# A mixture-of-experts layer after attention: the first expert product computed transposed, its weights loaded from HBM for each tile

## The chip, the cores and the metric

One core of one Trainium2 chip runs the whole kernel. The metric is the device time of one execution in microseconds (us), lower is better.

## The reference

One transformer layer on x of shape (4, 1024, 128), all in float32: attention with 16 heads of width 8, then a feed-forward layer with 8 experts, of which each token uses one. The part that the change touches is the second:

```
x = x + attention(layernorm(x))                     # 16 heads, rotary tables, softmax
n = layernorm(x)
expert_id = argmax(n @ wr + br)                     # one of E = 8 for each token
h = gelu(n @ w1[e] + b1[e])                         # (128 -> 512)
y = h @ w2[e] + b2[e]                               # (512 -> 128)
x = x + y of the token's own expert
```

w1 has shape (8, 128, 512), b1 (8, 512), w2 (8, 512, 128), b2 (8, 128).

## The kernel before

The kernel has four stages, one behind the other, each a block in which every engine has its own list of instructions. Semaphores order them. `project_inputs` makes the queries, keys and values. `attend` computes the attention, for 16 groups of a batch and four heads, and stores the context in HBM as `ctx_raw`.

`route` goes through the four batches in halves of 512 tokens. For each half TensorE turns the raw context (`raw`, loaded from `ctx_raw`, line 668; the turning is line 975), VectorE divides by the softmax sums (lines 822 and 827), TensorE multiplies by wo (line 990), VectorE adds the residual and normalizes (lines 837 to 844), TensorE computes the router's scores, and VectorE picks the expert and the token's slot. GpSimd scatters the rows into `sorted_rows` in HBM, in which each expert has a stretch of its own. At the stage's start SP issues the loads of all expert weights into SBUF (line 775, in the order w1, w2, b1, b2). w1 and b1 take 16 KB per partition each, b1 being spread to all 128 partitions. Behind them on SP come the raw loads of the second to fourth batch (line 668). Each of these waits until TensorE has turned the half that its buffer held. At the end VectorE writes down for each of 40 tiles its first row in `sorted_rows` (`row0`) and its expert (`expert`).

`expert_ffn` (line 1048) handles the 40 tiles (NSLOT) of 128 rows, one tile per step. The tiles run through a pipeline: step s takes tile s in, does the first product (UP) of tile s - 1, turns the hidden activations (TURN) of tile s - 2 and does the second product (DOWN) of tile s - 3. Two turns of four steps are written out, eight more turns are a loop at run time, and three steps drain it. The work of a tile:

- SP reads `row0` (lines 1128 and 1135) and loads `row_in` (the normalized row, line 1132), and for the DOWN tile `row_res` (the residual and the token's number, line 1139). Line 1138 waits, ahead of row_res, until the tile of four steps before has been stored.
- TensorE turns `row_in` (line 1237). ScalarE copies it to `x_t` (line 1208).
- TensorE multiplies x_t, as the stationary operand, by the expert's w1 of 512 columns (line 1229). The result has the tokens on the partitions. The expert's number is a register that TensorE's queue reads from `expert` (line 1121).
- VectorE adds the bias (line 1175), ScalarE applies gelu (line 1215), TensorE turns the four blocks of the result (line 1245), and VectorE copies them to `hid_t` (line 1183).
- TensorE multiplies each of the four blocks of hid_t by its block of w2 (line 1255).
- VectorE adds b2 and the residual (lines 1188 and 1195), and GpSimd scatters the result to `out` (line 1158).

PSUM tiles and pre, hid and hid_t have two buffers each; row_in, row_res, x_t and final have four. The profile calls w1_sb and w2_sb both w_sb, and b1_sb and b2_sb both b_sb.

Of the kernel before, what the change touches and what calls it, by code (L numbers as in the profile page):

```python
# [16 lines left out]
B, S, D = 4, 1024, 128  # L17
H, HD = 16, 8
E, F = 8, 512
EPS = 1e-5  # L20
P = 128
TILES = S // P
FC = F // P
# [19 lines left out]
BUFS = 4  # L43
# [14 lines left out]

def attention_ffn(nc, x, wq_t, wk_t, wv_t, wo_t, rope, ident, wr, br, w1, b1, w2, b2, tie, before, spare, plan, tokens, out):

# [8 lines left out]
    with ExitStack() as ctx:  # L69
# [15 lines left out]
        with ExitStack() as of_attention:  # L85
            def stack(name, n):
# [17 lines left out]

        w1_sb = sb("w1_sb", [P, E, F])
        w2_sb = sb("w2_sb", [P, E, FC, D])
        b1_sb = sb("b1_sb", [P, E, F])
        b2_sb = sb("b2_sb", [P, E, D])
        weights = ((w1_sb, w1.rearrange("e h f -> h e f")), (w2_sb, w2.rearrange("e (c p) h -> p e c h", p=P)),
                   (b1_sb, b1.rearrange("(o e) f -> o e f", o=1).to_broadcast([P, E, F])),  # L110
                   (b2_sb, b2.rearrange("(o e) f -> o e f", o=1).to_broadcast([P, E, D])))
        route(nc, x_all, ident_sb, ctx_raw, raw, raw_in, [tile for tile, _ in route_inputs], sorted_rows, weights, row0, expert)
        expert_ffn(nc, ident_sb, w1_sb, w2_sb, b1_sb, b2_sb, sorted_rows, row0, expert, out)


# [931 lines left out]

def expert_ffn(nc, ident_sb, w1_sb, w2_sb, b1_sb, b2_sb, sorted_rows, row0, expert, out):

# [3 lines left out]

    UP, TURN, DOWN = 1, 2, 3
    with ExitStack() as ctx:
# [11 lines left out]
        x_t = [sb(f"x_t{p}", [P, P]) for p in range(BUFS)]  # L1067
        pre = [sb(f"pre{p}", [P, F]) for p in range(2)]
        hid = [sb(f"hid{p}", [P, F]) for p in range(2)]
        hid_t = [sb(f"hid_t{p}", [P, FC, P]) for p in range(2)]  # L1070
        base = [sb(f"base{p}", [P, D]) for p in range(2)]
        final = [sb(f"final{p}", [P, D]) for p in range(BUFS)]
        gate_pool = sb("gate_pool4", [P, 2])
        xt_ps = [ps(f"xt4_ps{p}", [P, F]) for p in range(2)]
        h_ps = [ps(f"h_ps{p}", [P, F]) for p in range(2)]
        ht_ps = [ps(f"ht_ps{p}", [P, FC, P]) for p in range(2)]
        y_ps = [ps(f"y_ps{p}", [P, F]) for p in range(2)]

        gate_set = sem("gate_set4")
        gated = sem("gated4")  # L1080
        in_loaded = [sem(f"in_loaded{p}") for p in range(BUFS)]
        res_loaded = [sem(f"res_loaded{p}") for p in range(BUFS)]
        xt_done = sem("xt4_done")
# [3 lines left out]
        hid_ready = sem("hid_ready")  # L1087
        ht_ready = sem("ht_ready")
        ht_copied = sem("ht_copied")
        y_ready = sem("y_ready")  # L1090
# [32 lines left out]
        @block.sync  # L1123
        def _(sp):
            def step(turn, s):
                t, p, use = tile(turn, s, 0)
                if exists(turn, t):
                    first = sp.value_load(row0[0:1, bass.ds(t, 1)], min_val=0, max_val=E * CAP)  # L1128
                    if beyond(t, BUFS):

                        sp.wait_ge(xt_done, t - BUFS + 1)
                    sp.dma_start(row_in[p][:], sorted_rows[bass.ds(first, P), 0:D]).then_inc(in_loaded[p], 16)
                t, p, use = tile(turn, s, DOWN)
                if exists(turn, t):
                    first = sp.value_load(row0[0:1, bass.ds(t, 1)], min_val=0, max_val=E * CAP)
                    if beyond(t, BUFS):

                        sp.wait_ge(stored[p], 16 * use)
                    sp.dma_start(row_res[p][:], sorted_rows[bass.ds(first, P), D:ROW]).then_inc(res_loaded[p], 16)

            steps(sp, step)
# [24 lines left out]
        def _(dve):  # L1166
            def step(turn, s):
                t, p, use = tile(turn, s, UP)
                if exists(turn, t):
                    e = expert_of(dve, t)  # L1170
                    dve.wait_ge(h_ready, t + 1)
                    if beyond(t, 2):

                        dve.wait_ge(hid_ready, t - 1)
                    nc.vector.tensor_tensor(pre[p % 2][:], h_ps[p % 2][:], b1_sb[:, bass.ds(e, 1), :].rearrange("p o f -> p (o f)"),  # L1175
                                            ALU.add).then_inc(pre_ready, 1)
                t, p, use = tile(turn, s, TURN)
                if exists(turn, t):
                    dve.wait_ge(ht_ready, t + 1)
                    if beyond(t, 2):  # L1180

                        dve.wait_ge(y_ready, t - 1)
                    nc.vector.tensor_copy(hid_t[p % 2][:], ht_ps[p % 2][:]).then_inc(ht_copied, 1)  # L1183
                t, p, use = tile(turn, s, DOWN)
# [15 lines left out]
        def _(act):  # L1200
            def step(turn, s):
# [8 lines left out]
                if exists(turn, t):  # L1210
                    act.wait_ge(pre_ready, t + 1)
                    if beyond(t, 2):

                        act.wait_ge(ht_ready, t - 1)
                    nc.scalar.activation(hid[p % 2][:], pre[p % 2][:], ACT.Gelu).then_inc(hid_ready, 1)  # L1215
# [4 lines left out]
        def _(pe):  # L1220
            def step(turn, s):
                t, p, use = tile(turn, s, UP)
                if exists(turn, t):
                    e = expert_of(pe, t)
                    pe.wait_ge(xt_copied, t + 1)
                    if beyond(t, 2):

                        pe.wait_ge(pre_ready, t - 1)
                    nc.tensor.matmul(h_ps[p % 2][:], x_t[p][:], w1_sb[:, bass.ds(e, 1), :].rearrange("p o f -> p (o f)"),  # L1229
                                     start=True, stop=True).then_inc(h_ready, 1)  # L1230
                t, p, use = tile(turn, s, 0)
                if exists(turn, t):
# [4 lines left out]
                    nc.tensor.transpose(xt_ps[p % 2][:, 0:P], row_in[p][:], ident_sb[:]).then_inc(xt_done, 1)  # L1237
                t, p, use = tile(turn, s, TURN)
                if exists(turn, t):
                    pe.wait_ge(hid_ready, t + 1)  # L1240
                    if beyond(t, 2):

                        pe.wait_ge(ht_copied, t - 1)
                    for f in range(FC):
                        last = nc.tensor.transpose(ht_ps[p % 2][:, f, :], hid[p % 2][:, f * P:(f + 1) * P], ident_sb[:])  # L1245
                    last.then_inc(ht_ready, 1)
                t, p, use = tile(turn, s, DOWN)
                if exists(turn, t):
                    e = expert_of(pe, t)
                    pe.wait_ge(ht_copied, t + 1)  # L1250
                    if beyond(t, 2):

                        pe.wait_ge(final_ready, t - 1)
                    for f in range(FC):
                        last = nc.tensor.matmul(y_ps[p % 2][:, 0:D], hid_t[p % 2][:, f, :],  # L1255
                                                w2_sb[:, bass.ds(e, 1), f, :].rearrange("p o d -> p (o d)"),
                                                start=(f == 0), stop=(f == FC - 1))
                    last.then_inc(y_ready, 1)
# [64 lines left out]
```

## Time and profile before

| What | us |
|---|---|
| median of 3 runs | 1037.68 |
| lowest, highest | 1031.65, 1037.88 |
| the profiled execution | 1033.67 |
| its span, first to last instruction | 1030.7 |

In the profile a row of a timeline gives the start and the time taken in us, the engine, the line of the kernel, the operation, and what is written from what. An engine's name with a q (SPq, DVEq) is its queue, where registers, waits and DMA issues are handled; such instructions are not counted as busy. PE is TensorE's matmuls and PEld its loads of the stationary operand, DVE is VectorE, ACT ScalarE, POOL GpSimd. Square brackets hold the idle time ahead of an instruction and what ended it. A float32 product or turning of one block leaves one or two matmul records.

### The profile page before, as it was taken

The numbers are of one execution on the slowest core, as the hardware profiler recorded it, in microseconds if no ns is written. First come the engines' busy times: TensorE is split into PE (matmuls) and PEld (weight loads), VectorE is DVE, ScalarE is ACT, GpSimd is POOL, SyncE is SP. The second block draws the span as 40 slices with busy tenths as digits, with TensorE's granted clock in tenths as the row PEclk, the third lists the DMA queues.
The fourth block names the chain that finished last, engine by engine and source line by source line (L and its number), as shares of the span: only waits on it lengthen the run. The fifth ranks groups of instructions, "written<-read, shape, count | busy, mean of one in ns | idle before, by whom it ended". The sixth has DMA issues, their size and how long they took to land. (4 is left out here: it accounts for less than half of the span.)

```text
span 1030.7 us, 20019 instructions
## 1 busy us (share of the span) xinstructions
PE 898.4 (87%) x5185; PEld 297.0 (29%) x5186; DVE 795.6 (77%) x1174; ACT 635.9 (62%) x1212; POOL 153.5 (15%) x274
## 2 busy tenths in 40 slices
PE   4735899999999999999999999999987487369996
PEld 2410122222222222222222222222214476236664
DVE  6929799999999999999999999999901466636664
ACT  1220488888888888888888888888884011023331
POOL 4650000000000000000000000000000143314444
PEclk9765699999999999999999999999997666579999
DMA  4555132241332522414224133252334842322221
GB/s 112 181 168 177 46 97 78 81 124 56 103 96 62 134 60 87 116 54 122 76 80 126 52 104 94 63 134 55 92 119 132 290 135 89 81 51 74 67 68 33
DMA packets 62173, 102.24 MB, mean 99 GB/s; under 512 B 19915, under 2 KB 40782, under 8 KB 55905
## 3 DMA queue, kind: packets, MB, share of 16 engines
q1 hardware_dynamic: 58752, 95.06, 32.4%
q0 software_dynamic: 2816, 6.32, 1.8%
q10 hardware_dynamic: 576, 0.53, 0.2%
q8 instruction: 13, 0.21, 0.1%
q14 instruction: 16, 0.12, 0.0%
HBM read 76.55 MB, written 25.84 MB: 99 GB/s over the span
## 5 line engine op out<-in xcount | busy, mean ns | idle before, releaser
L542 DVE TENSOR_REDUCE neg_max<-m_ps 128x1 f32<-128x1024 f32 x512 | 601.6, 1219 | 59.9 <-PE m_ps L604 58.8
L578 ACT ACTIVATE probs<-s_ps 128x512 f32<-128x512 f32 x1024 | 553.9, 597 | 137.6 <-PE s_ps L623 132.9
L623 PE MATMUL s_ps<-exp_q,exp_k 75*128 75x512 bf16 x1024 | 311.7, 386 | 3.6 <-ACT probs L578 3.6
L634 PE MATMUL o_ps<-probs,v_sb 128*9 128x512 f32 x2048 | 268.6, 596 | 0.9 <-ACT probs L578 0.7
L604 PE MATMUL m_ps<-max_k,max_q 56*128 56x512 bf16 x1024 | 170.9, 398 | 30.2 <-DVE neg_max L542 16.4
L623 PEld LDWEIGHTS s_ps<-exp_q,exp_k 75*128 75x128 bf16 x1024 | 60.3, 97 | 291.0 <-ACT probs L578 288.9
L517 POOL TENSOR_TENSOR neg_pieces<-neg_t,zero_row 128x32 bf16<-128x32 f32 x32 | 8.1, 252 | 632.3 <-DVE neg_t L548 632.3
L604 PEld LDWEIGHTS m_ps<-max_k,max_q 56*128 56x128 bf16 x1024 | 48.8, 93 | 181.1 <-issue 114.9
L1175 DVE TENSOR_TENSOR pre<-h_ps,b_sb 128x512 f32<-128x512 f32 x40 | 27.7, 692 | 46.6 <-PE h_ps L1229 46.6
L634 PEld LDWEIGHTS o_ps<-probs,v_sb 128*9 128x9 f32 x2048 | 30.4, 88 | 106.4 <-ACT probs L578 90.1
L1208 ACT COPY x_t<-xt_ps 128x128 f32<-128x128 f32 x40 | 10.6, 266 | 72.8 <-PE xt_ps L1237 72.8
L1229 PE MATMUL h_ps<-w_sb,x_t 128*128 x80 | 46.5, 664 | 8.2 <-issue 5.8
L1158 POOL DMA_INDIRECT out<-final,row_res x40 | 39.9, 998 | 20.9 <-POOL gate_pool L1155 16.5
L1255 PE MATMUL y_ps<-w_sb,hid_t 128*128 x320 | 42.5, 276 | 0.3 <-issue 0.2
L381 PE MATMUL qk_ps<-xn_t,wqk_sb 128*128 128x512 f32 x32 | 25.9, 985 | 15.4 <-ACT xn_t L347 15.4
L1255 PEld LDWEIGHTS y_ps<-w_sb,hid_t 128*128 128x128 f32 x320 | 38.9, 192 | 0.7 <-issue 0.7
L975 PE MATMUL ct_ps<-ident_sb,raw 128*128 128x128 f32 x128 | 27.0, 399 | 13.6 <-DMA raw<-ctx_raw 9.9
L1215 ACT ACTIVATE hid<-pre 128x512 f32<-128x512 f32 x40 | 25.2, 630 | 21.6 <-DVE pre L1175 21.6
L799 POOL DMA_INDIRECT sorted_rows<-rows,slot x32 | 31.2, 976 | 9.0 <-issue 8.1
L975 PEld LDWEIGHTS ct_ps<-ident_sb,raw 128*128 128x128 f32 x128 | 25.8, 220 | 14.8 <-DMA raw<-ctx_raw 10.2
L812 DVE CAST before_sb<-before_f 128x256 bf16<-128x256 f32 x1 | 0.3, 294 | 37.9 <-PEq L403 37.9
L355 ACT COPY v_stage<-v_ps 128x128 f32<-128x128 f32 x32 | 5.8, 304 | 36.4 <-PE v_ps L387 23.0
(117 smaller groups left out, 497.7 us busy)
## 6 DMA issues: line engine op xcount, KB each, us to landing
max_q<-q_parts SPq DMA_DIRECT2D x68, 192.0 KB
max_k<-k_parts SPq DMA_DIRECT2D x68, 192.0 KB
exp_q<-q_parts SPq DMA_DIRECT2D x48, 192.0 KB
exp_k<-k_parts SPq DMA_DIRECT2D x48, 192.0 KB
ctx_raw<-ctx_sb SPq DMA_DIRECT2D x32, 256.0 KB, 3.3
raw<-ctx_raw SPq DMA_DIRECT2D x8, 1024.0 KB, 6.3
q_parts<-qk_pieces SPq DMA_DIRECT2D x4, 768.0 KB, 3.6
k_parts<-qk_pieces SPq DMA_DIRECT2D x4, 768.0 KB, 3.6
```

Source lines behind the costliest of these rows:

```text
L381: last = nc.tensor.matmul(qk_ps[:, t, h * HALF:(h + 1) * HALF], wqk_sb[:, t, :], xn_t[:, h * HALF:(h + 1) * HALF], start=True, stop=True)
L542: nc.vector.tensor_reduce(neg_max[:, hf, col:col + 1], m_ps[u % 2][:], mybir.AxisListType.XY, ALU.max, negate=True).then_inc(m_free, 1)
L578: nc.scalar.activation(probs[t % 2][:, j, :], s_ps[s_bank(par, n)][:], ACT.Exp, scale=QK_SCALE).then_inc(exp_done, 1)
L604: last = nc.tensor.matmul(m_ps[u % 2][:, kh, :], max_q[par][rows, j, qc * P:(qc + 1) * P], max_k[par][rows, j, kh * HALF:(kh + 1) * HALF], ...
L623: nc.tensor.matmul(s_ps[s_bank(par, n)][:], exp_k[par][0:SCORE_ROWS, j, kc * P:(kc + 1) * P], exp_q[par][0:SCORE_ROWS, j, hf * HALF:(hf + ...
L634: last = nc.tensor.matmul(o_ps[j * QUAD:j * QUAD + VW, :], v_sb[par][:, kc, j, :], probs[t % 2][:, j, :], start=(kc == 0), stop=(kc == TIL ...
L799: nc.gpsimd.indirect_dma_start(sorted_rows, bass.IndirectOffsetOnAxis(ap=slot[h][:, c:c + 1], axis=0), rows[h][:, c, :], None).then_inc(se ...
L975: last = nc.tensor.transpose(ct_ps[:, c * NG + g, :], raw[h][:, g, c * P:(c + 1) * P], ident_sb[:])
L1158: nc.gpsimd.indirect_dma_start(out, bass.IndirectOffsetOnAxis(ap=token, axis=0), final[p][:], None, bounds_check=B * S - 1, oob_is_err=Fal ...
L1175: nc.vector.tensor_tensor(pre[p % 2][:], h_ps[p % 2][:], b1_sb[:, bass.ds(e, 1), :].rearrange("p o f -> p (o f)"), ALU.add).then_inc(pre_r ...
L1229: nc.tensor.matmul(h_ps[p % 2][:], x_t[p][:], w1_sb[:, bass.ds(e, 1), :].rearrange("p o f -> p (o f)"), start=True, stop=True).then_inc(h_ ...
L1255: last = nc.tensor.matmul(y_ps[p % 2][:, 0:D], hid_t[p % 2][:, f, :], w2_sb[:, bass.ds(e, 1), f, :].rearrange("p o d -> p (o d)"), start=( ...
```

## The change

The first product is computed the other way round: a block of 128 columns of w1 is the stationary operand and x_t the moving one, four times for a tile. The result then has the 512 hidden features on the partitions, in four blocks, which is the form that the second product takes. The TURN step with its four turnings and VectorE's copy is gone, and DOWN follows UP by one step. b1 comes as a table with the features on the partitions (128 x 8 x 4), and the bias is repeated along the tokens.

w1 is no longer kept in SBUF. SP loads the 256 KB of the tile's expert from HBM to `up`, one of four buffers, right behind row_in. For that it reads the tile's expert number and waits until the first product of the tile four steps before is done.

```diff
--- before.py
+++ after.py
@@ -102,15 +102,13 @@
             attend(nc, *stacks, v_sb, max_in, exp_in, parts_out, v_out, q_parts, k_parts, v_ones, shift_rows, ctx_raw,
                    raw, raw_in, route_inputs, route_inputs_in)
 
-        w1_sb = sb("w1_sb", [P, E, F])
         w2_sb = sb("w2_sb", [P, E, FC, D])
-        b1_sb = sb("b1_sb", [P, E, F])
+        b1_sb = sb("b1_sb", [P, E, FC])
         b2_sb = sb("b2_sb", [P, E, D])
-        weights = ((w1_sb, w1.rearrange("e h f -> h e f")), (w2_sb, w2.rearrange("e (c p) h -> p e c h", p=P)),
-                   (b1_sb, b1.rearrange("(o e) f -> o e f", o=1).to_broadcast([P, E, F])),
+        weights = ((w2_sb, w2.rearrange("e (c p) h -> p e c h", p=P)), (b1_sb, b1_t),
                    (b2_sb, b2.rearrange("(o e) f -> o e f", o=1).to_broadcast([P, E, D])))
         route(nc, x_all, ident_sb, ctx_raw, raw, raw_in, [tile for tile, _ in route_inputs], sorted_rows, weights, row0, expert)
-        expert_ffn(nc, ident_sb, w1_sb, w2_sb, b1_sb, b2_sb, sorted_rows, row0, expert, out)
+        expert_ffn(nc, ident_sb, w1, w2_sb, b1_sb, b2_sb, sorted_rows, row0, expert, out)
 
 
...
@@ -1045,13 +1043,13 @@
...
-    UP, TURN, DOWN = 1, 2, 3
...
+    UP, DOWN = 1, 2
...
@@ -1065,28 +1063,26 @@
         row_in = [sb(f"row_in{p}", [P, D]) for p in range(BUFS)]
         row_res = [sb(f"row_res{p}", [P, ROW - D]) for p in range(BUFS)]
         x_t = [sb(f"x_t{p}", [P, P]) for p in range(BUFS)]
-        pre = [sb(f"pre{p}", [P, F]) for p in range(2)]
-        hid = [sb(f"hid{p}", [P, F]) for p in range(2)]
-        hid_t = [sb(f"hid_t{p}", [P, FC, P]) for p in range(2)]
+        pre = [sb(f"pre{p}", [P, FC, P]) for p in range(2)]
+        hid = [sb(f"hid{p}", [P, FC, P]) for p in range(2)]
+        up = [sb(f"up{p}", [P, F]) for p in range(BUFS)]
         base = [sb(f"base{p}", [P, D]) for p in range(2)]
         final = [sb(f"final{p}", [P, D]) for p in range(BUFS)]
         gate_pool = sb("gate_pool4", [P, 2])
         xt_ps = [ps(f"xt4_ps{p}", [P, F]) for p in range(2)]
-        h_ps = [ps(f"h_ps{p}", [P, F]) for p in range(2)]
-        ht_ps = [ps(f"ht_ps{p}", [P, FC, P]) for p in range(2)]
+        h_ps = [ps(f"h_ps{p}", [P, FC, P]) for p in range(2)]
         y_ps = [ps(f"y_ps{p}", [P, F]) for p in range(2)]
 
...
@@ -1130,6 +1126,11 @@
 
                         sp.wait_ge(xt_done, t - BUFS + 1)
                     sp.dma_start(row_in[p][:], sorted_rows[bass.ds(first, P), 0:D]).then_inc(in_loaded[p], 16)
+                    e = expert_of(sp, t)
+                    if beyond(t, BUFS):
+
+                        sp.wait_ge(h_ready, t - BUFS + 1)
+                    sp.dma_start(up[p][:], w1[bass.ds(e, 1)].rearrange("o h f -> (o h) f")).then_inc(up_loaded[p], 16)
                 t, p, use = tile(turn, s, DOWN)
                 if exists(turn, t):
                     first = sp.value_load(row0[0:1, bass.ds(t, 1)], min_val=0, max_val=E * CAP)
@@ -1172,15 +1173,9 @@
                     if beyond(t, 2):
 
                         dve.wait_ge(hid_ready, t - 1)
-                    nc.vector.tensor_tensor(pre[p % 2][:], h_ps[p % 2][:], b1_sb[:, bass.ds(e, 1), :].rearrange("p o f -> p (o f)"),
+                    nc.vector.tensor_tensor(pre[p % 2][:], h_ps[p % 2][:],
+                                            b1_sb[:, bass.ds(e, 1), :].rearrange("p o c -> p (o c)").unsqueeze(2).to_broadcast([P, FC, P]),
                                             ALU.add).then_inc(pre_ready, 1)
-                t, p, use = tile(turn, s, TURN)
-                if exists(turn, t):
-                    dve.wait_ge(ht_ready, t + 1)
-                    if beyond(t, 2):
-
-                        dve.wait_ge(y_ready, t - 1)
-                    nc.vector.tensor_copy(hid_t[p % 2][:], ht_ps[p % 2][:]).then_inc(ht_copied, 1)
                 t, p, use = tile(turn, s, DOWN)
                 if exists(turn, t):
                     e = expert_of(dve, t)
@@ -1211,7 +1206,7 @@
                     act.wait_ge(pre_ready, t + 1)
                     if beyond(t, 2):
 
-                        act.wait_ge(ht_ready, t - 1)
+                        act.wait_ge(y_ready, t - 1)
                     nc.scalar.activation(hid[p % 2][:], pre[p % 2][:], ACT.Gelu).then_inc(hid_ready, 1)
 
             steps(act, step)
@@ -1221,13 +1216,14 @@
             def step(turn, s):
                 t, p, use = tile(turn, s, UP)
                 if exists(turn, t):
-                    e = expert_of(pe, t)
                     pe.wait_ge(xt_copied, t + 1)
                     if beyond(t, 2):
 
                         pe.wait_ge(pre_ready, t - 1)
-                    nc.tensor.matmul(h_ps[p % 2][:], x_t[p][:], w1_sb[:, bass.ds(e, 1), :].rearrange("p o f -> p (o f)"),
-                                     start=True, stop=True).then_inc(h_ready, 1)
+                    pe.wait_ge(up_loaded[p], 16 * (use + 1))
+                    for f in range(FC):
+                        last = nc.tensor.matmul(h_ps[p % 2][:, f, :], up[p][:, f * P:(f + 1) * P], x_t[p][:], start=True, stop=True)
+                    last.then_inc(h_ready, 1)
                 t, p, use = tile(turn, s, 0)
                 if exists(turn, t):
                     pe.wait_ge(in_loaded[p], 16 * (use + 1))
@@ -1235,24 +1231,15 @@
 
                         pe.wait_ge(xt_copied, t - 1)
                     nc.tensor.transpose(xt_ps[p % 2][:, 0:P], row_in[p][:], ident_sb[:]).then_inc(xt_done, 1)
-                t, p, use = tile(turn, s, TURN)
-                if exists(turn, t):
-                    pe.wait_ge(hid_ready, t + 1)
-                    if beyond(t, 2):
-
-                        pe.wait_ge(ht_copied, t - 1)
-                    for f in range(FC):
-                        last = nc.tensor.transpose(ht_ps[p % 2][:, f, :], hid[p % 2][:, f * P:(f + 1) * P], ident_sb[:])
-                    last.then_inc(ht_ready, 1)
                 t, p, use = tile(turn, s, DOWN)
                 if exists(turn, t):
                     e = expert_of(pe, t)
-                    pe.wait_ge(ht_copied, t + 1)
+                    pe.wait_ge(hid_ready, t + 1)
                     if beyond(t, 2):
 
                         pe.wait_ge(final_ready, t - 1)
                     for f in range(FC):
-                        last = nc.tensor.matmul(y_ps[p % 2][:, 0:D], hid_t[p % 2][:, f, :],
+                        last = nc.tensor.matmul(y_ps[p % 2][:, 0:D], hid[p % 2][:, f, :],
                                                 w2_sb[:, bass.ds(e, 1), f, :].rearrange("p o d -> p (o d)"),
                                                 start=(f == 0), stop=(f == FC - 1))
                     last.then_inc(y_ready, 1)
@@ -1303,7 +1290,7 @@
         "wr": np.asarray(L0_ffn_wr),
         "br": np.broadcast_to(np.asarray(L0_ffn_br), (P, E)),
         "w1": np.asarray(L0_ffn_w1),
-        "b1": np.asarray(L0_ffn_b1),
+        "b1_t": np.asarray(L0_ffn_b1).reshape(E, FC, P).transpose(2, 0, 1),
         "w2": np.asarray(L0_ffn_w2),
         "b2": np.asarray(L0_ffn_b2),
         "tie": np.broadcast_to(np.arange(E, 0, -1, dtype=np.float32), (P, E)),
```

## Rows read from the trace of the kernel before

**Rows 1.** The page's part 2: TensorE's granted clock in 40 slices, tenths

```profile
PEclk9765699999999999999999999999997666579999
```

**Rows 2.** Windows, one loop turn: us, busy (x count) of PE, PEld, DVE, ACT, POOL; clock, DMA

```profile
980.70:991.80 11.10, 10.25 (x62) 7.40 (x61) 7.36 (x17) 3.58 (x8) 4.74 (x9) 1.00 0.27 70
```

**Rows 3.** Timeline of SP, one loop turn: start us, us taken, issue

```profile
969.51 0.34 SPq L1139 DMA_DIRECT2D row_res<-sorted_rows  x1
970.76 0.33 SPq L1132 DMA_DIRECT2D row_in<-sorted_rows  x1
971.94 0.33 SPq L1139 DMA_DIRECT2D row_res<-sorted_rows  x1
...
976.94 0.33 SPq L1139 DMA_DIRECT2D row_res<-sorted_rows  x1
978.43 0.33 SPq L1132 DMA_DIRECT2D row_in<-sorted_rows  x1
980.67 0.34 SPq L1139 DMA_DIRECT2D row_res<-sorted_rows  x1
```

**Rows 4.** Timeline of SP, the two turns ahead of the loop

```profile
907.84 3.65 SPq L1132 DMA_DIRECT2D row_in<-sorted_rows  x4
...
922.79 0.33 SPq L1139 DMA_DIRECT2D row_res<-sorted_rows  x1
924.13 0.33 SPq L1132 DMA_DIRECT2D row_in<-sorted_rows  x1
```

**Rows 5.** Waits of SP's queue in the expert stage: total us, times, longest

```profile
SPq L1139 <- DMA out<-final,row_res: 12.7, 14, 2.0
```

**Rows 6.** Instructions of two lines in SP's queue, ns min/median/max, first and last start

```profile
L1128 SPq TENSOR_LOAD <-row x40: 265/268/325, 907.1 to 1008.2; - x40
...
L487 SPq DMA_DIRECT2D ctx_raw<-ctx_sb x16: 349/354/362, 159.9 to 784.0; - x16
...
DMA to landing us min/median/max: 2.0/2.0/2.0
```

**Rows 7.** Timeline of the route stage around its longest stall

```profile
788.48 13.45 SPq L775 DMA_DIRECT2D b_sb<-b  x2
...
802.30 27.41 SPq L668 DMA_DIRECT2D raw<-ctx_raw  x4
...
804.63 2.08 PE L990 MATMUL o_ps<-wo_sb,mixed_t 128*128 128x128 f32 x8
...
810.56 1.11 DVE L844 TENSOR_SCALAR rows<-rows,mv,rstd 128x128 f32<-128x128 f32 x4
...
816.65 3.33 PE L975 MATMUL ct_ps<-ident_sb,raw 128*128 128x128 f32 x16 [9.94 <-DMA raw<-ctx_raw]
...
820.01 0.56 DVE L822 RECIPROCAL inv_sum<-ct_ps 128x64 f32<-128x64 f32 x1 [8.35 <-PE ct_ps L975]
```

**Rows 8.** DMA issues: KB each, us to landing

```profile
w_sb<-w SPq DMA_DIRECT2D x1, 2048.0 KB, 10.2
b_sb<-b SPq DMA_DIRECT2D x1, 2048.0 KB, 21.5
```

**Rows 9.** Timeline, one tile's TensorE work at the higher clock

```profile
978.99 1.12 PE L1229 MATMUL h_ps<-w_sb,x_t 128*128 x2
...
980.06 0.60 PE L1245 MATMUL ht_ps<-ident_sb,hid 128*128 128x128 f32 x4
...
980.50 1.06 PE L1255 MATMUL y_ps<-w_sb,hid_t 128*128 x8
```

**Rows 10.** Timeline of the last tile

```profile
1017.57 1.12 PE L1229 MATMUL h_ps<-w_sb,x_t 128*128 x2
...
1018.83 0.69 DVE L1175 TENSOR_TENSOR pre<-h_ps,b_sb 128x512 f32<-128x512 f32 x1 [0.77 <-PE h_ps L1229]
...
1019.56 0.63 ACT L1215 ACTIVATE hid<-pre 128x512 f32<-128x512 f32 x1 [2.05 <-DVE pre L1175]
...
1023.62 0.29 DVE L1195 TENSOR_TENSOR final<-y_ps,base 128x128 f32<-128x128 f32 x1 [0.21 <-PE y_ps L1255]
```

More of the change, by code:

```diff
@@ L56, in s_last_user, with attention_ffn @@
     return (i - 1) * (STEPS * G) + (last + 1)
-def attention_ffn(nc, x, wq_t, wk_t, wv_t, wo_t, rope, ident, wr, br, w1, b1, w2, b2, tie, before, spare, plan, tokens, out):
+def attention_ffn(nc, x, wq_t, wk_t, wv_t, wo_t, rope, ident, wr, br, w1, b1_t, w2, b2, tie, before, spare, plan, tokens, out):
     q_parts = nc.dram_tensor("q_parts", (PIECES, NIT, HD, G, S), BF16).ap()
@@ L1045, in _, with expert_ffn @@
             nc.tensor.matmul(count_ps, before_sb[:, 1, :], taken_bf[:], start=True, stop=True).then_inc(count_ready, 1)
-def expert_ffn(nc, ident_sb, w1_sb, w2_sb, b1_sb, b2_sb, sorted_rows, row0, expert, out):
-    UP, TURN, DOWN = 1, 2, 3
+def expert_ffn(nc, ident_sb, w1, w2_sb, b1_sb, b2_sb, sorted_rows, row0, expert, out):
+    UP, DOWN = 1, 2
     with ExitStack() as ctx:
@@ L1081, in expert_ffn @@
         in_loaded = [sem(f"in_loaded{p}") for p in range(BUFS)]
+        up_loaded = [sem(f"up_loaded{p}") for p in range(BUFS)]
         res_loaded = [sem(f"res_loaded{p}") for p in range(BUFS)]
@@ L1087, in expert_ffn @@
         hid_ready = sem("hid_ready")
-        ht_ready = sem("ht_ready")
-        ht_copied = sem("ht_copied")
         y_ready = sem("y_ready")
```

## Prediction

> **What bounds the kernel now.** I read the granted clock over the span first: up to 786 us the attention runs with TensorE at the upper level, then comes a route stage with a mixed clock, then the expert stage [rows 1]. The change touches only the last two, so 0 to 786 us is taken over as it is. The expert stage runs from SP's first load of a row number at 907.1 to the end at 1030.7, 123.6 us for 40 tiles. In one loop turn of four tiles (11.1 us) TensorE is busy 10.25, VectorE 7.36, ScalarE 3.58, GpSimd 4.74, at a clock of 1.00 (2.4 GHz) and a DMA share of 0.27 [rows 2]. By busy time TensorE is the limit.
>
> Second, the engine that is never counted as busy: SP. Its timeline shows when each DMA is issued. From one row_res to the same one a turn later are 11.16 us with eight DMAs. The step to a row_in takes 1.25, the step to a row_res 1.18, and where the loop branches lies 1.49 in place of 1.25 [rows 3]. The issue itself is 0.33 of that; the rest is loading the row number from SBUF (0.27), register arithmetic and the address [rows 3, 6]. The eight steps and the branch add up to 4 x 1.25 + 4 x 1.18 + 0.24 = 9.96 us of SP's own work. The one long step, 978.43 to 980.67, is 1.06 over its like, and SP's list of waits has one line for the stage: it waits for the store of a tile four back [rows 3, 5]. So SP is free for only some 1.2 us of 11.16, 0.30 us a tile. It is as good as full, beside a TensorE that is as good as full. In the two turns written out ahead of the loop it is full: four row_in in 3.65 us are (3.65 - 0.33) / 3 = 1.11 us apart [rows 4].
>
> **Part 1, the weights leave the route stage.** SP issues w1 (2 MB), w2 (2 MB), b1 spread to all partitions (2 MB), b2 (0.5 MB) and only then the raw context of the second batch [rows 7, 8]. The b1 and b2 issues take 13.45 us, since the queue is full, so the first raw load goes out at 802.30. TensorE is through with its earlier work at 804.63 + 2.08 = 806.7 and waits 9.94 us for that raw load. The changed kernel leaves out w1 and all but 16 KB of b1: 4 MB. From 788.5 to 816.6 the queue moved those 6.5 MB and 1 MB of raw, some 270 GB/s; 4 MB less is about 15 us earlier, some 801.6, ahead of 806.7. The stall goes. What is late next is VectorE: its norms of the half before end at 810.56 + 1.11 = 811.67, and the next step on it, the reciprocal, came at 820.01 [rows 7]. So I take 820.01 - 811.67 = **8.3 us off**, not 9.9. Bounds: 9.9 if all of the wait comes back, and about 5 if w2's small rows keep the queue blocked longer. The later raw loads didn't stall and give nothing.
>
> **Part 2, TensorE, VectorE and ScalarE in the expert stage.** The first product becomes four matmuls of 128 columns. It has the form of the second product, 1.06 us for eight records, in place of 1.12 [rows 9]: nothing. The turning step goes, 0.60 us of TensorE a tile [rows 9], with the copy of its result on VectorE, and one load of an expert number in TensorE's queue. The bias add keeps its 128x512 form and its 0.69 us, with the bias repeated along the columns; I take it at the same price, and since VectorE is busy 7.36 of 11.1 and loses the copies, even a doubled add would stay hidden [rows 2, 10]. TensorE then needs about 1.06 + 1.06 + 0.3 for turning the rows (one block, where four take 0.60) = 2.4 us a tile. If it were the limit, this would be a gain.
>
> **Part 3, SP gets a third DMA per tile.** Ahead of each w1 load SP reads the expert number, forms an address and a value to wait for, and issues. That is what a row_in step does, with another table. Its price: 1.25 as the row_in step, and 0.02 more because a 128 x 2 KB transfer is issued in 0.354 and not 0.333 us [rows 3, 6]: 1.27. Bounds: 0.9 if address and wait value cost next to nothing (load 0.27, issue 0.35, and the gaps between), 1.5 if the loop needs further register work. A turn is then 9.96 + 4 x 1.27 = 15.04 us, **3.76 a tile** in place of 2.79. Queued behind each w1 on SP are row_res and the next tile's row_in, and TensorE waits for both kinds in order. The new wait (w1 into a buffer used four tiles back) and the store's wait now look back 15 us and cost nothing. So the stage goes from a near tie to SP alone, and what TensorE and VectorE lose is idle time.
>
> The sentence on dispatch: the Trainium skill, DMA: Bandwidth & Descriptors, section Anatomy of one DMA, puts the sequencer's own dispatch of a DMA at about 50 ns. By it each w1 load would cost 0.3 us less, and the estimate would be 12 us lower (40 x 0.3), still slower than before. The trace disagrees: the issue record alone is 0.333 [rows 3].
>
> **The sum**, from the stage's first SP instruction. First issue at 0.73 (907.84 - 907.1). The two turns ahead of the loop hold 8 row_in, 8 w1 and 6 row_res (row_res now follows two steps behind, not three), 22 steps of 1.11: the last at 0.73 + 21 x 1.11 = 24.0. Into the loop 1.34, as 922.79 to 924.13 now [rows 4]: 25.4. Seven turns of 15.04: 130.7. In the eighth three tiles of 1.25 + 1.18 + 1.27 = 3.70, then 1.27 to the last w1: 143.0. It lands 2.0 later, by the store of the same shape [rows 6]: 145.0. Product 1.06, add 0.69, gelu 0.63, product 1.06 and some 0.4 between them [rows 9, 10] give final at 148.9. From final to the end 7.1 as now, 1023.62 to 1030.7 [rows 10]: 156.0. Now it is 123.6, so +32.4. With part 1, +32.4 - 8.3 = **+24.1 us**. The profiled execution took 1033.67 (its span 1030.7 and 3.0 around it): 1057.8. It lies 4 us under the median of the runs, 1037.68; from the median it is 1061.8. I say 1060. About 1% is what a measurement of this kernel can tell from no change.
>
> **Rivals.** (a) SP's third step is hidden, and the kernel gets faster. The place is the 0.30 us a tile that SP is idle; if the w1 step cost no more than that, a turn would fall to SP's 9.96, for the store's wait goes with the shorter pipeline: 8 x 1.2 = 9.6 off, and 8.3 in the route stage, 1020. The whole kernel breaks even at about 0.5 us a step (0.30 + 8.3 / 40). For it: TensorE loses 0.6 us a tile. Against it: a row number's load and an issue alone, 0.27 + 0.33, already pass that [rows 3, 6]. Between (a) and the forecast lies a step of 0.6 to 0.9, 1033 to 1047.
>
> (b) TensorE falls to 1.2 GHz. It would be busy some 2.4 of 3.76 us, where now it is busy 10.25 of 11.1 [rows 2], and in the route stage, with gaps, it is mostly at the lower level [rows 1]. Eight records of this shape took 2.08 at the lower level [rows 7], so two products are 4.2, and turning the rows and the queue's gaps make about 4.6 a tile, over SP's 3.76. For all of the stage that is 0.84 x 38 = 32 us more, 1092. Against it: at 4.6 a tile TensorE has no idle time, and after a few us of such work at the stage's start the clock was up. So a mixture is likelier, whose mean stays near 3.8, and costs up to 15 us. The Trainium skill, TensorE: Matmul & The Clock Gate, section Loop structure matters more than you think, warns of just this, a DMA wait in every tile letting the clock fall. By that rule in full the time is (b)'s 1092.
>
> (c) The change doesn't do what it says, because w1 lands late: a tile's 256 KB every 3.76 us is 70 GB/s beside what runs now, against the 270 of part 1. I give it nothing of its own.
>
> **How the numbers follow.** SP alone as worked out, 1048 to 1075: 0.72. Clock mostly low, 1075 to 1095: 0.12. A cheap third step, 1033 to 1047: 0.08. Hidden, near 1020: 0.08. The range leaves out (a) and the upper half of (b): 1046 to 1080, which also takes the bounds 0.9 and 1.5 of the step (-15, +9) and 5 to 9.9 for part 1 (+3, -2), though not all at once. Slower by over 1% (over 1048): 0.86. Within 1%: 0.07. Faster by over 1% (under 1027): 0.07.
>
> **What would show it.** SP's timeline of the loop: three DMAs per tile about 1.2 apart, a turn of 15 us, and no wait of SP in it. TensorE idle over a third of the stage, released by the w1 load. The route stage: no wait of TensorE for raw, the reciprocal near 811.7. I am wrong if SP's steps shrink with the third one, if the raw load is still late, or if the clock's row for the expert stage stays at 0.5 and TensorE's products follow one another without idle time.

## The result and the profile after

| | before | after |
|---|---|---|
| median, us | 1036.99 (4 runs) | 1059.77 (4 runs) |
| lowest to highest | 1031.65 to 1037.88 | 1056.90 to 1062.36 |
| span of the profiled execution | 1030.7 | 1059.4 |

The change makes the kernel slower: the ratio of after to before is 1.023, 95% interval 1.0184 to 1.0276, so that it is slower is clear, and whether by more than 2% is not. The forecast was 1060.

The spans differ by 28.7 us, and three places add up to that. The attention stage, whose code is the same, ended 2.5 later in this execution (the first DMA of the route stage at 789.02 and not at 786.52; the kernels below, with the same attention, had it from 786.98 to 791.21). The route stage is 5.9 shorter: 120.6 from that DMA to the expert stage's first load of a row number (907.1) before, 114.7 (to 903.7) after. The expert stage takes 155.7 in place of 123.6: 32.1 more. The rows are the route stage's first DMA before and after, and the loads of the row number after:

```profile
786.52 0.33 SPq L773 DMA_DIRECT2D sorted_rows<-spare_sb  x1
789.02 0.33 SPq L771 DMA_DIRECT2D sorted_rows<-spare_sb  x1
L1124 SPq TENSOR_LOAD <-row x40: 263/270/288, 903.7 to 1043.1; - x40
```

SP's queue in one loop turn after, which answers to [rows 3]; the columns are start, us taken and the issue:

```profile
972.30 0.33 SPq L1140 DMA_DIRECT2D row_res<-sorted_rows  x1
973.91 0.34 SPq L1128 DMA_DIRECT2D row_in<-sorted_rows  x1
975.08 0.33 SPq L1133 DMA_DIRECT2D up<-w  x1
976.38 0.33 SPq L1140 DMA_DIRECT2D row_res<-sorted_rows  x1
977.67 0.34 SPq L1128 DMA_DIRECT2D row_in<-sorted_rows  x1
978.84 0.33 SPq L1133 DMA_DIRECT2D up<-w  x1
...
987.08 0.33 SPq L1140 DMA_DIRECT2D row_res<-sorted_rows  x1
```

Twelve DMAs lie in a turn, 987.08 - 972.30 = 14.78 us, each 1.1 to 1.3 behind the last but for the step from 972.30 to 973.91, 1.6, which holds the loop's branch. SP works without a pause. Its list of waits over the whole expert stage holds only the two at the stage's bounds; the wait for a store [rows 5] is gone:

```profile
SPq L1053 <- PEq L1053: 10.5, 1, 10.5
SPq L676 <- PEq L676: 2.5, 1, 2.5
```

The page's chain that ended last names it. Before, it led through TensorE's products; after, through SP's queue. The first line below is by engine, the second by line of the kernel: 1124 and 1117 are the loads of the row and the expert number:

```profile
SPq 9%; issue 4%; POOL 1%; DMA 0%; PE 0%; DVE 0%; POOLq 0%; DVEq 0%
SPq L1124 2%; SPq L1117 2%; SPq L1136 1%; SPq L1133 1%; SPq L1128 1%; SPq L1140 1%; POOL out L1159 1%; DMA row_res<-sorted_rows 0%; DMA row_in<-sorted_rows 0%; PE y_ps L1242 0%; POOL gate_pool L1156 0%; PE h_ps L1225 0%; SPq L1106 0%; SPq L1139 0%; PE xt_ps L1233 0%
```

The windows of that turn and of the whole stage (us, busy and count of PE, PEld, DVE, ACT, POOL, granted clock, DMA share, GB/s) answer to [rows 2]:

```profile
972.30:987.08 14.78, 9.93 (x68) 8.27 (x68) 5.10 (x12) 3.67 (x9) 4.72 (x8) 1.00 0.45 120
903.70:1059.40 155.70, 102.87 (x680) 87.01 (x680) 51.04 (x120) 37.11 (x81) 47.36 (x81) 0.93 0.41 115
```

TensorE is busy 9.93 of 14.78, where it was 10.25 of 11.1, and over the stage 102.87 of 155.7. The clock is 1.00 in the turn and 0.93 over the stage. It is 0.50 (1.2 GHz) at the stage's start. It fell to 0.50 twice more in the loop, just after TensorE had waited 1.66 and 0.98 us for a row_in, and was back at 1.00 by 941 and by 952. From 953 to 1050 it stayed at 1.00. Two windows inside the falls:

```profile
938.00:940.00 2.00, 2.00 (x11) 2.00 (x11) 0.58 (x2) 0.00 (x0) 0.07 (x1) 0.50 0.54 183
948.00:950.00 2.00, 2.00 (x11) 2.00 (x11) 0.43 (x2) 0.25 (x1) 0.00 (x0) 0.50 0.37 95
```

SP's pace didn't follow: of the two turns the second took 14.7 us like the later ones, and the first, at 15.1, has its one long step ahead of the fall (931.98 to 933.49). The waits of VectorE and TensorE that bear on the loads (total us, times, longest; "issue" stands where the profile shows nothing that was waited for):

```profile
DVE base L1183 <- DMA row_res<-sorted_rows: 53.7, 36, 1.9
PE xt_ps L1233 <- DMA row_in<-sorted_rows: 33.9, 33, 15.6
PE y_ps L1242 <- issue: 21.0, 34, 0.7
PE h_ps L1225 <- DMA up<-w: 1.8, 2, 1.3
```

VectorE waits for row_res and TensorE for row_in, both just issued too late. Of the 33.9 us, 15.6 are the one wait at the stage's start, which was 16.3 before; the other 32 make 18.3. The 21.0 ahead of the second product lie where the program has TensorE's queue read the tile's expert number (line 1117, 0.30 us each). That they are owed to it was not tested; with SP setting the pace they need not cost anything. For w1 TensorE waited 1.8 us in all. The route stage, which answers to [rows 7]:

```profile
790.50 5.77 SPq L773 DMA_DIRECT2D b_sb<-b_t  x1
...
797.11 28.41 SPq L666 DMA_DIRECT2D raw<-ctx_raw  x4
...
807.67 2.08 PE L988 MATMUL o_ps<-wo_sb,mixed_t 128*128 128x128 f32 x8
...
809.54 2.70 PE L973 MATMUL ct_ps<-ident_sb,raw 128*128 128x128 f32 x16
...
813.61 1.11 DVE L842 TENSOR_SCALAR rows<-rows,mv,rstd 128x128 f32<-128x128 f32 x4
...
814.64 0.55 DVE L820 RECIPROCAL inv_sum<-ct_ps 128x64 f32<-128x64 f32 x1
```

The small b1 load still sits 5.77 us in SP's queue behind w2, but the raw load goes out at 797.11, and TensorE turns the second batch's first half (line 973) without waiting for it. The reciprocal follows the end of the norms at once.

### The profile page after: what moved, and what is told of

It is laid out like the page before. It is cut to its first block and busy times, and to the rows that moved or that the text cites. A ratio compares the mean times of both kernels' runs of the same rounds, so it can differ in the third digit from the quotient of the medians.

```text
span 1059.4 us, 20144 instructions
## 1 busy us (share of the span) xinstructions
PE 897.5 (85%) x5265; PEld 310.1 (29%) x5266; DVE 773.8 (73%) x1134; ACT 636.1 (60%) x1212; POOL 153.3 (14%) x274
## 5 line engine op out<-in xcount | busy, mean ns | idle before, releaser
L1242 PE MATMUL y_ps<-w_sb,hid 128*128 x320 | 48.0, 295 | 22.4 <-issue 21.0
L1183 DVE TENSOR_TENSOR base<-row_res,b_sb 128x128 f32<-128x128 f32 x40 | 11.7, 293 | 54.5 <-DMA row_res<-sorted_rows 53.7
L1225 PE MATMUL h_ps<-x_t,up 128*128 128x128 f32 x320 | 48.0, 297 | 2.3 <-DMA up<-w 1.8
L1242 PEld LDWEIGHTS y_ps<-w_sb,hid 128*128 128x128 f32 x320 | 40.7, 199 | 29.2 <-issue 29.0
L1225 PEld LDWEIGHTS h_ps<-x_t,up 128*128 128x128 f32 x320 | 42.1, 205 | 5.1 <-ACT x_t L1203 2.3
L1233 PE MATMUL xt_ps<-ident_sb,row_in 128*128 128x128 f32 x40 | 13.2, 330 | 33.9 <-DMA row_in<-sorted_rows 33.9
L379 PE MATMUL qk_ps<-xn_t,wqk_sb 128*128 128x512 f32 x32 | 22.9, 882 | 17.6 <-ACT xn_t L345 17.6
```

The costliest lines, as they stand in the source:

```text
L379: last = nc.tensor.matmul(qk_ps[:, t, h * HALF:(h + 1) * HALF], wqk_sb[:, t, :], xn_t[:, h * HALF:(h + 1) * HALF], start=True, stop=True)
L1225: last = nc.tensor.matmul(h_ps[p % 2][:, f, :], up[p][:, f * P:(f + 1) * P], x_t[p][:], start=True, stop=True)
L1242: last = nc.tensor.matmul(y_ps[p % 2][:, 0:D], hid[p % 2][:, f, :], w2_sb[:, bass.ds(e, 1), f, :].rearrange("p o d -> p (o d)"), start=(f ...
```

## The experiments

Each kernel ran beside the kernel before on the same chip. "A step" of SP is all that it does for one DMA.

### One thing added to the kernel before: a third load per tile that nobody reads

```diff
                     sp.dma_start(row_in[p][:], ...)
+                    e = expert_of(sp, t)
+                    if beyond(t, BUFS):
+                        sp.wait_ge(up_loaded[p], 16 * use)
+                    sp.dma_start(up[p][:], w1[bass.ds(e, 1)]...).then_inc(up_loaded[p], 16)
```

> The kernel before, with one thing added: SP also loads the tile's w1 (256 KB) into a buffer that nobody reads, with the same expert number, address and a wait that has long been met. Nothing is transposed and the route stage is as before. Theory (a third step on SP is all of the loss): a turn of 15.0 us in place of 11.2, 8 x 3.8 = 31 us, and about 7 more in the two turns ahead of the loop: 1037 + 38 = 1075. Rival (the loss is from the transposed product, or from TensorE waiting for the load): within 5 us of 1037.

Measured: 1070.9 (1066.4 to 1073.7) against 1034.5, ratio 1.034 [1.029, 1.039]. A third step on SP costs 36 us, 4 us under the expected time, with nothing else changed but the 256 KB a tile that come with it (the next experiment doubles those). SP's turn:

```profile
957.67 0.33 SPq L1134 DMA_DIRECT2D row_in<-sorted_rows  x1
958.82 0.33 SPq L1139 DMA_DIRECT2D up<-w  x1
959.99 0.33 SPq L1146 DMA_DIRECT2D row_res<-sorted_rows  x1
...
972.53 0.33 SPq L1134 DMA_DIRECT2D row_in<-sorted_rows  x1
```

That is 14.86 us a turn, with an untransposed product that never waits for the load. So the loss needs neither the transposed product nor a wait for w1.

### The changed kernel with twice the bytes per w1 load

```diff
-        up = [sb(f"up{p}", [P, F]) for p in range(BUFS)]
+        up = [sb(f"up{p}", [P, 2, F]) for p in range(BUFS)]
-                    sp.dma_start(up[p][:], w1[bass.ds(e, 1)].rearrange("o h f -> (o h) f"))...
+                    sp.dma_start(up[p][:], w1[bass.ds(e, 1)].rearrange("o h f -> h o f").to_broadcast([P, 2, F]))...
```

> The changed kernel with every w1 load twice as large: each row of 2 KB is written twice side by side, 512 KB a tile by the same one DMA, and the product reads the first copy. Theory (SP's work, not bytes): the same pace, 1060 to 1063, the few us for a later landing of the first and the last load. Rival (bytes set the pace): the stage would be up to twice as long, over 1100.

Measured: 1060.7 (1059.5 to 1062.5), ratio to before 1.024 [1.021, 1.028], the same as the changed kernel. The load lands after 3.5 us and not 2.5, and now TensorE does wait for it, 24.7 us in 35 waits and not 1.8 in 2:

```profile
up<-w SPq DMA_DIRECT2D x40, 512.0 KB, 3.5
PE h_ps L1225 <- DMA up<-w: 24.7, 35, 2.6
```

The time didn't follow: SP's turn is 14.9 us (958.42 to 973.36 between two row_in issues), and its list of waits shows none in the loop. Only the load that TensorE is seen to wait for is another one. Bytes and landing are not the limit.

### The changed kernel with a fixed expert number

```diff
-                    e = expert_of(sp, t)
-                    sp.dma_start(up[p][:], w1[bass.ds(e, 1)].rearrange("o h f -> (o h) f"))...
+                    sp.dma_start(up[p][:], w1[p])...
```

> The changed kernel with w1 loaded by a fixed number (the buffer's, 0 to 3) and not by the tile's expert, so the output is another one; the bytes, the count of DMAs and the wait stay. Left out are SP's load of the expert number and the address arithmetic. Theory (SP's work per DMA): the step falls from 1.2 to about 0.55 us, 0.65 x 38 = 25 us less, about 1035. Rival (bytes or landing): 1060. Rival (only the number of DMAs counts, each with a fixed price): 1060 as well, with three steps of about 1.2 us left in SP's timeline.

Measured: 1030.9 (1027.9 to 1032.7), ratio to before 0.996 [0.994, 0.998]. The same number of DMAs and the same bytes, 29 us less than the changed kernel and 4 under the expected time; the output is another one, since the tile's own expert is left out. SP's timeline:

```profile
958.71 0.34 SPq L1128 DMA_DIRECT2D row_in<-sorted_rows  x1
959.10 0.43 SPq L1132 DMA_DIRECT2D up<-w  x1
960.48 0.33 SPq L1139 DMA_DIRECT2D row_res<-sorted_rows  x1
...
970.39 0.34 SPq L1128 DMA_DIRECT2D row_in<-sorted_rows  x1
```

The w1 issue comes 0.39 behind row_in and takes 0.43 itself; a turn is 970.39 - 958.71 = 11.68 us, 3.1 less for four steps. SP paused once in the loop, for 0.4 us, so against the 9.96 us of a turn without the third load (next experiment) such a step costs 1.72 / 4 = 0.43 us, and the full one (14.78 - 9.96) / 4 = 1.2. So two thirds of a step are the load of the expert number from SBUF and what is worked out from it, not the DMA.

### The changed kernel with w1 issued by ScalarE's queue

SP's step loses the lines of the w1 load, and ScalarE's gets them ahead of the copy to x_t. The first product comes one step later.

```diff
-    UP, DOWN = 1, 2
+    UP, DOWN = 2, 3
...
+                    e = expert_of(act, t)
+                    if beyond(t, BUFS):
+                        act.wait_ge(h_ready, t - BUFS + 1)
+                    act.dma_start(up[p][:], w1[bass.ds(e, 1)]...).then_inc(up_loaded[p], 16)
```

> The changed kernel with the w1 load issued from ScalarE's queue and not SP's, and the first product one step later, so that the load has a full step to land. Theory (SP's issue work sets the stage, 14.7 us a turn with three DMAs): SP is back at two steps a tile, some 10 us a turn. ScalarE's queue takes over 1.2 us a tile beside 0.27 + 0.63 of work. The tile's pace falls from 3.69 to about 2.6 us, 36 tiles long: 39 us less, about 1021 us, faster than the kernel before. Rival (the 256 KB a tile, or their landing, set the pace): the bytes are the same, so about 1060. Rival (TensorE sets it, transposed or not): no better than 1045.

Measured: 1013.9 (1010.5 to 1017.2), ratio to before 0.979 [0.975, 0.984]. The same transfers from another queue turn the loss of 23 us into a gain of 21; the expectation, with a pace of 2.6 us a tile, was 7 us too high. The later first product isn't the reason: the kernel below with one load for the whole row keeps the changed kernel's order of products and is as fast. SP's turn of eight steps:

```profile
957.84 0.34 SPq L1128 DMA_DIRECT2D row_in<-sorted_rows  x1
959.12 0.33 SPq L1135 DMA_DIRECT2D row_res<-sorted_rows  x1
...
967.80 0.34 SPq L1128 DMA_DIRECT2D row_in<-sorted_rows  x1
```

It takes 967.80 - 957.84 = 9.96 us, the sum of steps that the prediction made for SP's own work, and SP has no pause in it. So SP still sets the pace here, at 2.49 us a tile.

### The kernel before with w1 and b1 loaded behind the second batch's raw loads

```diff
-            for dst, src in weights:
+            for dst, src in weights[1::2]:
                 sp.dma_start(dst[:], src).then_inc(weights_in, 16)
+            for h in range(2):
+                sp.wait_ge(heads_t, 1 + h)
+                load_raw(sp, ctx_raw, 1, h, raw, raw_in)
+            for dst, src in weights[0::2]:
+                sp.dma_start(dst[:], src).then_inc(weights_in, 16)
-            with sp.Fori(1, B) as b:
+            with sp.Fori(2, B) as b:
```

> The kernel before with one thing moved: SP issues w2 and b2 first, then the raw loads of the second batch, and only then w1 and b1. All bytes are still loaded. Theory (the stall of the route stage came from w1 and b1 in the queue ahead of the raw load, and its end is worth some 8 us, whatever happens in the expert stage): 1035 - 8 = 1027, with no wait of TensorE for raw in the second batch. Rival (the 4 MB stall the third batch's raw load in turn): a wait of some us appears there and the time is 1031 to 1035.

Measured: 1028.0 (1024.4 to 1028.2), ratio to before 0.9915 [0.9885, 0.9945], 7.8 us. The reciprocal of the second batch's first half comes 24.6 us behind the stage's first DMA (25.6 in the changed kernel, 33.5 before), and no wait for raw appears later:

```profile
791.04 0.33 SPq L773 DMA_DIRECT2D sorted_rows<-spare_sb  x1
...
798.78 4.04 SPq L668 DMA_DIRECT2D raw<-ctx_raw  x2
...
815.67 0.55 DVE L827 RECIPROCAL inv_sum<-ct_ps 128x64 f32<-128x64 f32 x1
```

So the end of the raw load's stall is worth about 8 us by itself, and it needed no change in the expert stage.

### The transposed product without an HBM load: ScalarE copies the tile's w1

w1 stays in SBUF, loaded as in the experiment before, and ScalarE copies the tile's expert to the fixed place from which the product takes its stationary operand. SP and TensorE are as in the kernel whose w1 ScalarE's queue loads.

```diff
+                    e = expert_of(act, t)
+                    if beyond(t, BUFS):
+                        act.wait_ge(h_ready, t - BUFS + 1)
+                    nc.scalar.copy(up[p][:], w1_sb[:, bass.ds(e, 1), :]...).then_inc(up_copied, 1)
```

> The transposed product without the HBM load: w1 stays in SBUF (loaded behind the second batch's raw loads), and ScalarE copies the tile's expert, 128x512, to the fixed buffer, some 0.6 us; the first product comes one step later. SP has its two steps a tile. Theory (SP's two steps, 9.96 us a turn, set the stage): the pace of the kernel whose w1 load ScalarE issues, 2.49 us a tile, so about 1013. Rival (the route stage has its 2 MB back and stalls): 1020. Rival (ScalarE, with 0.27 + 0.63 + 0.63 and its register work, becomes the limit): pace above 2.6, over 1018.

Measured: 1010.8 (1010.2 to 1013.9), ratio to before 0.9765 [0.973, 0.980]. The pace is that of the kernel whose w1 ScalarE loads: (979.45 - 939.53) / 16 = 2.50 us from one row turning to the next.

```profile
939.53 0.27 PE L1239 MATMUL xt_ps<-ident_sb,row_in 128*128 128x128 f32 x1
...
979.45 0.27 PE L1239 MATMUL xt_ps<-ident_sb,row_in 128*128 128x128 f32 x1
```

### The changed kernel with one load for the whole row

```diff
-BUFS = 4
+BUFS = 8
-                    sp.dma_start(row_in[p][:], sorted_rows[bass.ds(first, P), 0:D])...
...
-                    sp.dma_start(row_res[p][:], sorted_rows[bass.ds(first, P), D:ROW])...
...
+                    sp.dma_start(row_all[p][:], sorted_rows[bass.ds(first, P), :]).then_inc(in_loaded[p], 16)
```

> The changed kernel with row_in and row_res as one load of the whole row (1028 bytes a partition), and eight buffers in place of four, since a row is now held until its tile is stored. w1 is still loaded by SP, so SP has two steps a tile and not three. Theory (the count of SP's steps): 1.25 + 1.17 and little for the loop, 2.45 us a tile in place of 3.69, 38 tiles: 47 less, about 1013. Rival (only the w1 load, its bytes or its landing hurts): 1055 to 1060.

Measured: 1011.0 (1009.7 to 1014.1), ratio to before 0.975 [0.972, 0.979]. SP loads w1 for each tile, just as in the changed kernel; one step less per tile takes 49 us off. The loop's turn has eight tiles here:

```profile
959.54 0.34 SPq L1126 DMA_DIRECT2D row_all<-sorted_rows  x1
...
979.47 0.34 SPq L1126 DMA_DIRECT2D row_all<-sorted_rows  x1
```

A tile is (979.47 - 959.54) / 8 = 2.49 us, the pace of the kernel whose w1 ScalarE's queue loads, and SP's list of waits shows none in the loop.

### SP with one step a tile: with the w1 load on ScalarE's queue, with ScalarE's copy, and untransposed

> Both: one load of the whole row on SP, and the w1 load on ScalarE's queue, with eight buffers. SP has one step a tile, 1.25 us. Theory: SP no longer sets anything, the limit goes to TensorE (1.06 + 1.06 + 0.3, with overlap 1.9 where it was not held up) or to ScalarE (0.27 + 0.63 + 1.2 of queue work = 2.1), so 2.1 us a tile in place of 2.49: 15 us under the kernel whose w1 load ScalarE issues, about 999. Rival (that kernel was held by TensorE all along, not by SP): no better than 1010.

> The transposed product with w1 in SBUF and ScalarE's copy of the tile's expert, and in addition one load of the whole row on SP, with eight buffers. Theory (SP's two steps held its relative at 2.49 us a tile; now TensorE does, at 2.2 or a little under): 38 x 0.28 = 11 less than 1011, about 1000, the fastest of all. Rival (ScalarE, with 1.53 us of work and 0.6 of register loads, is the next limit at about 2.4): 1007.

> The kernel before, untransposed, with SP relieved: one load of the whole row for each tile, eight buffers, and w1 and b1 loaded behind the second batch's raw loads. It tells what the transposition itself is worth once SP is out of the way. Theory (TensorE then sets the pace, with 1.12 + 0.27 + 0.60 + 1.06 and the gaps, 2.44 us a tile where it was not held up): 40 x 0.32 = 13 under the kernel with the late weights, about 1015. The same thing transposed runs at 2.2 us a tile, so the transposition is worth 0.24 x 40 = 10 us. Rival (SP never held the kernel before): 1028.

The edits are those above, put together. Measured: w1 loaded by ScalarE's queue 1006.5 (1004.8 to 1007.9), ratio 0.971 [0.967, 0.975]; w1 copied by ScalarE 1001.7 (1000.1 to 1003.2), ratio 0.968 [0.965, 0.971], the fastest of all; untransposed 1024.7 (1024.2 to 1025.6), ratio 0.990 [0.988, 0.993]. SP now waits in all three, for the stores: 35.7, 31.9 and 51.0 us in all. The windows of the first show TensorE busy 38.54 of 40 us:

```profile
940.00:980.00 40.00, 38.54 (x309) 35.04 (x310) 22.43 (x53) 15.64 (x36) 20.57 (x37) 1.00 0.68 204
```

Row turnings 16 tiles apart, of ScalarE's copy and of the untransposed kernel:

```profile
938.93 0.27 PE L1230 MATMUL xt_ps<-ident_sb,row_all 128*128 128x128 f32 x1
...
974.27 0.27 PE L1230 MATMUL xt_ps<-ident_sb,row_all 128*128 128x128 f32 x1
```

```profile
939.78 0.27 PE L1233 MATMUL xt_ps<-ident_sb,row_all 128*128 128x128 f32 x1
...
983.25 0.27 PE L1233 MATMUL xt_ps<-ident_sb,row_all 128*128 128x128 f32 x1
```

That is 2.21 and 2.72 us a tile; with the w1 load on ScalarE's queue it is 2.22. The first expectation was low by 7 us, 0.12 x 38 = 4.6 of it since a pace of 2.1 was not reached (the rest is open), the second by 2. For some tiles near the stage's start TensorE took 1.90 us each (w1 loaded by ScalarE's queue, products starting at 914.94 and 916.84). What holds the pace at 2.2 later was not tested. The third missed by 10: I took TensorE's 2.44 us from a stretch of undisturbed steps, but over many tiles the untransposed kernel doesn't keep that up, and its 2.72 is close to the 2.79 of before. So SP's idle 0.30 us a tile in the kernel before was real: with SP out of the way it is only 0.07 us a tile faster. Over 40 tiles that is 3 us, within what the intervals of this kernel and of the one with the late weights leave open. That TensorE set the rest is read from its busy time (61.98 of 65 us from 925 to 990), and no run shows it. The transposition is worth (2.72 - 2.21) x 40 = 20 us once SP is out of the way, twice what I expected; the totals differ by 23 and 18.

## Why the prediction came out as it did

**The cause was right, and the experiments show it.** SP alone set the stage. Adding only the third load gave the loss, doubling the bytes left the time as it was, and taking work from SP in three ways (fixed number, another queue, one row load) gave 29, 46 and 49 us back.

**That the median lies 0.2 us from the 1060 of the forecast is luck.** The runs spread from 1056.90 to 1062.36. The profiled spans differ by 28.7 us and not by 24.1: 2.5 come from the attention stage, which varies from one execution to the next, and 2.4 from a route stage that gained less than forecast.

**SP's third step**: 1.27 was forecast. A turn measured 14.78 and not 15.04, so the step is (14.78 - 9.96) / 4 = 1.2: most steps are nearer 1.17 than 1.25 where three follow one another, and the issue of 128 x 2 KB took 0.333 like the others. Ahead of the loop the 22 steps were (928.10 - 904.47) / 21 = 1.13 apart, forecast 1.11, and 1.34 led into the loop, as forecast.

**The expert stage**: +32.1 measured, +32.4 forecast. Two errors of 1.8 and 1.5 us cancel: the last w1 issue came 141.2 us behind the stage's start (143.0 forecast), and from there to the last `final` it took 7.4 and not 5.9. The load landed after 2.5 and not 2.0, and from landing to `final` it took 4.9 and not 3.9, mostly in the gaps between the steps of the last tile:

```profile
1044.94 0.33 SPq L1133 DMA_DIRECT2D up<-w  x1
...
1047.60 1.13 PE L1225 MATMUL h_ps<-x_t,up 128*128 128x128 f32 x8
...
1049.60 0.69 DVE L1176 TENSOR_TENSOR pre<-h_ps,b_sb 128x512 f32<-128x512 f32 x1 [0.69 <-issue]
...
1051.09 1.15 PE L1242 MATMUL y_ps<-w_sb,hid 128*128 x8 [1.43 <-DVE final L1190]
...
1052.34 0.29 DVE L1190 TENSOR_TENSOR final<-y_ps,base 128x128 f32<-128x128 f32 x1 [0.61 <-PE y_ps L1242]
```

**Part 1**: -8.3 was forecast, -5.9 is what this execution shows. The reciprocal moved by 7.9 (33.5 to 25.6 us behind the stage's first DMA), so the mechanism and nearly the size were right. The 2 us lost again lie behind it, 89.1 us to the end of the stage where it had been 87.1. Five kernels below have the same route code (fixed number, double bytes, w1 by ScalarE's queue with two and with one row load, one row load with w1 on SP). There the rest took 87.2 to 89.0, and the whole stage 111.1 to 113.0, which is 7.6 to 9.5 less than 120.6. So 8.3 was a good size, and the profiled execution of the changed kernel had the longest route stage of the six. What makes it vary by 2 us with the same code is open. The end of the stall alone gave 7.8.

**The step that missed** is who waits. Part 3 had TensorE wait for row_in and row_res, queued behind each w1, but the sign that the prediction named was TensorE released by the w1 load. TensorE was idle a third of the stage (102.87 of 155.7 busy). In the loop its releases came from row_in, 18.3 us, and 21.0 lay ahead of the second product without one that the profile shows; it is VectorE that waited for row_res, 53.7. For w1 it was 1.8: the load is used one step later than the row that is issued just ahead of it, so it has nearly always landed. With the load landing 1 us later TensorE waited 24.7 us for it, at the same time in all. It changes nothing in the sum, since all three hang on the same queue, but a reader of the waits alone would blame the rows in one kernel and the bytes of w1 in the other.

**The rivals.** A hidden step had to cost under 0.30 us; even the one with a fixed number cost 0.43. The 1020 was also too low for its own condition: taking 9.6 off the loop supposes a step that costs nothing, and at 0.30 a step only part 1's 8.3 comes off. The prediction's break-even, at about 0.5 us a step, is borne out: with 0.43 the ratio was 0.996. The clock (1092) didn't stay down: 0.93 over the stage, at a TensorE busy for two thirds of it. It did fall twice in the loop, but came back within 4 us each time, and SP's pace didn't suffer. The Trainium skill (TensorE: Matmul & The Clock Gate, Loop structure matters more than you think) warns of a clock lost to a long DMA wait between matmuls. This trace agrees only in those two short stretches; the waits for a row after 953, of 0.2 to 0.8 us in nearly every tile, left the clock at 1.00. The Trainium skill's 50 ns for a sequencer's dispatch (DMA: Bandwidth & Descriptors, Anatomy of one DMA) stand in an account of DMAs that GpSimd issues, and they are not what an issue costs SP in these traces: 0.333 us for the issue record, and 1.2 with the number and the address.

## What to carry to other kernels

Count the issuing queue as an engine: add up its steps over one loop turn from the times between its issues, take off its waits, and compare with the turn. A load with an address from a run-time number costs it 1.2 us here, of which the DMA itself is a third, so merge loads that use the same number, or give one to a queue with time to spare, before adding one. A stall that a change removes by the way, as the raw load's here, should be tried alone: moving two loads behind it gave 8 us with no other change. And the load that an engine is seen to wait for need not be the one that costs the time.

## What the runs showed of the hardware that was not expected

- The number's load and the address, more than the DMA, make up a step: 1.2 us with them, 0.43 with a fixed address.
- 512 KB by one DMA cost SP 0.38 to 0.39 us to issue, 256 KB 0.33; it landed after 3.5 us in place of 2.5, without a change in the kernel's time.
- TensorE at about two thirds busy, with an idle time in every tile, had its upper clock (granted clock 1.00, 2.4 GHz) from 953 to 1050 without a break. Before that it fell twice to 1.2 GHz, each time for 3 to 4 us.
- A small load (16 KB) held SP's queue for 5.77 us behind 2 MB of w2 in rows of 512 bytes.
